# One table of offsets and steps for the due times of a four-layer graph kernel

**Trace summary.** How to read it: one execution, slowest core, us unless ns; L and a number is a source line. 1 busy time by engine, 2 the same in 40 slices (tenths; PEclk the granted TensorE clock), 3 DMA queues, 4 the chain that set the end, 5 groups by cost and what they waited for, 6 DMA issues and landing times. The chain is left out here.

```text
span 2063.0 us, 30466 instructions
## 1 busy us (share of the span) xinstructions
PE 1735.1 (84%) x10360; PEld 667.7 (32%) x10360; DVE 1624.6 (79%) x2811; ACT 1168.7 (57%) x2115; POOL 586.8 (28%) x413
## 2 busy tenths in 40 slices
PE   3466788878889988998899988998799989998777
PEld 1022432423243423533253323433143425322212
DVE  5999899789988898879978898879977785365261
ACT  4100234325765567555765567455755696697585
POOL 6000145313430254104430344114420451253000
PEclk8678899979999999999999999999999999999859
DMA  7564443154314522253305521353214311400210
GB/s 277 192 212 143 123 134 102 32 177 135 112 37 144 158 93 72 90 178 114 107 32 159 167 95 51 111 162 108 93 32 136 106 31 48 132 26 17 78 36 11
DMA packets 144952, 219.81 MB, mean 107 GB/s; under 512 B 10080, under 2 KB 86368, under 8 KB 144800
## 3 DMA queue, kind: packets, MB, share of 16 engines
q1 hardware_dynamic: 143648, 213.68, 33.4%
q10 hardware_dynamic: 1152, 4.19, 0.5%
HBM read 177.61 MB, written 40.11 MB: 106 GB/s over the span
## 5 line engine op out<-in xcount | busy, mean ns | idle before, releaser
L1106 DVE SCALAR_TENSOR_TENSOR ring<-rho,cj,edges 128x1024 f32<-128x1024 f32 x512 | 699.0, 1410 | 114.4 <-PE psX L1430 52.3
L1020 ACT ACTIVATE pair<-psX 128x512 f32<-128x512 f32 x1024 | 542.5, 605 | 263.2 <-PE psX L1469 262.7
L858 POOL TENSOR_SCALAR pair<-pair 128x1024 f32<-128x1024 f32 x256 | 325.7, 1284 | 613.4 <-ACT pair L1020 612.9
L1468 PE MATMUL psX<-qs,ks 96*128 96x512 f16 (+1 forms) x1024 | 399.4, 390 | 35.6 <-DVE chunk L1324 14.6
L1469 PE MATMUL psX<-absent,identb 128*128 128x512 fp8e4 x1024 | 397.1, 388 | 0.0
L1375 PE MATMUL psX<-ring,vp 128*32 128x512 f32 x2048 | 282.6, 675 | 100.4 <-DVE ring L1106 80.1
L1296 DVE CUSTOM_DVE_ANT_0 psX<-psX,absrow 128x1024 f32<-128x1024 f32 x256 | 309.5, 1234 | 50.7 <-PE psX L1452 50.1
L993 ACT ACTIVATE psX<-psX,mcol 128x1024 f32<-128x1024 f32 x256 | 278.3, 1088 | 111.2 <-DVE mcol L1296 110.5
L1494 PE MATMUL psX<-pair,vals 128*32 128x512 f32 x2048 | 280.0, 614 | 4.0 <-ACT den_log L1031 2.3
L868 POOL TENSOR_TENSOR U<-U,chunk 128x512 f32<-128x512 f32 x112 | 170.7, 1524 | 284.0 <-DVE chunk L1324 283.8
L1468 PEld LDWEIGHTS psX<-qs,ks 96*128 96x128 f16 (+1 forms) x1024 | 100.8, 98 | 382.6 <-issue 180.7
(11 more groups left out here) (127 smaller groups left out, 1496.5 us busy)
## 6 DMA issues: line engine op xcount, KB each, us to landing
edges<-edge_d SPq DMA_DIRECT2D x128, 512.0 KB, 3.3
rho<-rows_d SPq DMA_DIRECT2D x64, 512.0 KB, 5.4
absrow<-absent_d SPq DMA_DIRECT2D x64, 256.0 KB, 2.6
xb<-xs_d SPq DMA_DIRECT2D x32, 512.0 KB, 4.4
parts_d<-hilo SPq DMA_DIRECT2D x32, 512.0 KB, 5.0
xs_d<-xb SPq DMA_DIRECT2D x24, 512.0 KB, 3.2
qs<-parts_d SPq DMA_DIRECT2D x48, 256.0 KB, 4.0
ks<-parts_d SPq DMA_DIRECT2D x48, 256.0 KB, 3.9
```

Source lines behind the costliest of these rows:

```text
L858: nc.gpsimd.tensor_scalar(tile, tile, math.exp(CLIP), math.exp(-CLIP), ALU.min, ALU.max).then_inc(s_clip, 1)
L1020: nc.scalar.activation(pair[:, 2 * (m % 2) + h // 2, (h % 2) * HALF:(h % 2 + 1) * HALF], slot(use), ACT.Exp)\
L1106: nc.vector.scalar_tensor_tensor(g_buf(stage), rho_buf(("rho", b, h)), cj[:, b % 2, jt, h:h + 1], edges[:, e % EDGES, :], ALU.max, ALU.mul ...
L1468: mm(o, ks[l][0:n_rows, h, jt * P:(jt + 1) * P], qs[l][0:n_rows, h, cols], start=True, stop=False)
```

**Old kernel.**

| what | before |
|---|---|
| median of three runs | 2066.66 us |
| the profiled execution | 2064.86 us |
| its span | 2063.0 us |
| TensorE (PE) busy | 1735.1 us (84%) |
| VectorE (DVE) busy | 1624.6 us (79%) |
| ScalarE (ACT) busy | 1168.7 us (57%) |
| GpSimd (POOL) busy | 586.8 us (28%) |
| mean granted TensorE clock | 0.933 of full speed |

**Computes.**

```python
# layer 0: 8 heads, layer 1: one head; additive scores, leaky ReLU, mask by adj
e = leaky_relu(e_src[..., :, None] + e_dst[..., None, :], slope)     # layer 0 adds beta * log(adj + eps)
x = layernorm(x + (softmax(where(adj > 0, e, -inf)) @ x_proj) @ W_out.T)   # layer 0
x = layernorm(x + relu(softmax(where(adj > 0, e1, -1e9)) @ (x @ W)))       # layer 1
# layer 2: 4 heads, softmax within each chunk of 128 keys, summed over 8 chunks
s = where(mask == 0, -10, clip(q @ k.T / sqrt(32), -10, 10))
x = layernorm(x + layernorm_affine(x + sum_j(softmax_c(s_j) @ v_j) @ Wo.T + bo))
# layer 3: 4 heads, softmax over all 1024 keys
x = layernorm(x + softmax(where(adj == 0, -inf, q @ k.T / sqrt(32))) @ v @ wo.T + bo)
```

**Change tried.** All due times come from one table: a slot of 228.31 us per batch, offsets of five stages in it, and steps between tiles and units. The orders of the shared buffers, which were written out slot by slot, are now sorted by these due times; the wait of U3 is taken from such an order too. Core of the diff:

```diff
-SLOT = 215.0
+SLOT = 228.31
+ONE_AT = 217.0
+TWO_AT = 432.85
+MAXIMA_AT = 660.59
+THREE_AT = 767.27
+TILE_STEP = 2.63
+L1_STEP = 2.86
+TWO_STEP = 6.11
+THREE_STEP = 7.84
...
+class Times:
+    def __init__(self, b):
+        self.tiles = b * SLOT
+        self.one = b * SLOT + ONE_AT
+        self.two = b * SLOT + TWO_AT
+        self.maxima = b * SLOT + MAXIMA_AT
+        self.three = b * SLOT + THREE_AT
+    def tile(self, g, jt, q):
+        return self.tiles + 2.0 + TILE_STEP * (32 * g + 4 * jt + q)
+    def tile1(self, u):
+        return self.one + L1_STEP * u + 40.0
+    def unit(self, layer, i):
+        return self.two + TWO_STEP * i if layer == 2 else self.three + THREE_STEP * i
+    def project(self, layer):
+        return {1: self.one + 12.0, 2: self.one + 72.0, 3: self.two + 17 * TWO_STEP + 24.0}[layer]
...
-            for g in range(2):
-                if n < B:
-                    self.tiles += [(("mul", n, g, jt, q), ("gmm", n, g, jt)) for jt in range(NT) for q in range(4)]
...
-                if g == 0 and one:
-                    self.tiles += [(("l1", n - 1, u), ("l1mm", n - 1, u)) for u in range(8)]
...
+                tiles += [(at.tile(g, jt, q), (("mul", b, g, jt, q), ("gmm", b, g, jt))) for jt in range(NT) for q in range(4)]
...
+            tiles += [(at.tile1(u), (("l1", b, u), ("l1mm", b, u))) for u in range(8)]
+            rows.append((at.project(1) + 8.0, (("rho1", b), ("l1", b, 7))))
...
-        return n * SLOT + (2.0 + 12.0 * jt + 3.0 * q if g == 0 else 127.0 + 12.0 * jt + 3.0 * q)
...
-            t, half = t0 + 100.0 + 2.5 * u + 3.0 * (u // 4), u // 4
+            t, half = at.tile1(u), u // 4
...
-            main_unit(t0 + 4.0 + 7.0 * i, 2, b, i)
+            main_unit(at.unit(2, i), 2, b, i)
...
-        t0 = (b + 3) * SLOT
-        project(t0 + 0.5, 3, b)
+        project(at.project(3), 3, b)
+        t0 = at.maxima
...
-                t = t0 + 20.0 + 2.8 * (4 * it + h)
+                t = t0 + 2.8 * (4 * it + h)
...
-            main_unit(t0 + 118.0 + 6.5 * i, 3, b, i)
+            main_unit(at.unit(3, i), 3, b, i)
```

More of the change, by code:

```diff
@@ L62, in width, with load @@
     return 1 if stage[0] in ONE_BANK else 2
+class Times:
[13 more added lines that the diff above has]
+        return {1: self.one + 12.0, 2: self.one + 72.0, 3: self.two + 17 * TWO_STEP + 24.0}[layer]
+    def load(self, s):
+        return {0: self.one - 15.0, 1: self.one + 35.0, 2: self.two + 51.0, 5: self.two + 52.0, 3: self.three + 67.0}[s]
@@ L65 @@
 class Sequences:
     def __init__(self, B):
[L69 to L78, removed]
-            for g in range(2):
-                if n < B:
-                    self.tiles += [(("mul", n, g, jt, q), ("gmm", n, g, jt)) for jt in range(NT) for q in range(4)]
-                    self.row_uses += [(("rho", n, 4 * g + q), ("mul", n, g, NT - 1, q)) for q in range(4)]
-                    self.edges += [(n, g, jt) for jt in range(NT)]
-                    self.u0.append((("gev", n, g), ("ut", n, g)))
-                if g == 0 and one:
-                    self.tiles += [(("l1", n - 1, u), ("l1mm", n - 1, u)) for u in range(8)]
[L87 to L99, removed]
@@ new lines, in __init__ @@
+        self.at = [Times(b) for b in range(B)]
+        units, tiles, rows, u0, lds, xts, u3, edges, absents = [], [], [], [], {0: [], 1: [], 2: []}, [], [], [], []
+        for b, at in enumerate(self.at):
+            units += [(at.unit(layer, i), (layer, b, i)) for layer in (2, 3) for i in range(2 * NT)]
+            for g in range(2):
+                tiles += [(at.tile(g, jt, q), (("mul", b, g, jt, q), ("gmm", b, g, jt))) for jt in range(NT) for q in range(4)]
+                rows += [(at.tile(g, 0, q), (("rho", b, 4 * g + q), ("mul", b, g, NT - 1, q))) for q in range(4)]
+                edges += [(at.tile(g, jt, 0), (b, g, jt)) for jt in range(NT)]
+                u0.append((at.tile(g, NT - 1, 3) + 3.0, (("gev", b, g), ("ut", b, g))))
+                u0.append((at.tile1(4 * g + 3) + 3.0, (("gev1", b, g), ("xadd1", b, g))))
+            u0.append((at.one, (("htc", b), ("wout", b))))
+            tiles += [(at.tile1(u), (("l1", b, u), ("l1mm", b, u))) for u in range(8)]
+            rows.append((at.project(1) + 8.0, (("rho1", b), ("l1", b, 7))))
+            for s, i in X_OF.items():
+                if s != 4:
+                    lds[i].append((at.load(s), ("ld", b, s)))
+            xts += [(at.project(layer), (layer, b)) for layer in (1, 2, 3)]
+            u3 += [(at.project(1) + 9.0, ("vm1", b)), (at.unit(3, NT), ("u3", b))]
+            absents += [(at.maxima + 11.2 * it, (b, it)) for it in range(NT)]
@@ L100, in __init__, with in_time @@
+        def in_time(items):
+            return [item for _, item in sorted(items)]
+        self.units, self.tiles, self.row_uses, self.u0 = in_time(units), in_time(tiles), in_time(rows), in_time(u0)
+        self.lds, self.xts = {i: in_time(q) for i, q in lds.items()}, in_time(xts)
+        self.u3s, self.edges, self.absents = in_time(u3), in_time(edges), in_time(absents)
+        self.stacks = [x for x in self.xts if x[0] > 1]
         self.drains = [u for u in self.units if u[0] == 2]
@@ L104, in __init__, with u3_freed_by @@
         self.row_no = {t: i for i, (t, _) in enumerate(self.row_uses)}
+    def u3_freed_by(self, name, b):
+        i = self.u3s.index((name, b))
+        if not i:
+            return None
+        older, b = self.u3s[i - 1]
+        return ("l1mm", b, 7) if older == "vm1" else ("out", 3, b)
     def tile_freed_by(self, stage):
@@ L193, in project @@
                 step(t1 + 2.0, ("wg1", b, half), ("dm1", b, half), ("top1", b, 1), when(b, "l1mm", b - 1, 7))
-                step(t1 + 3.0, ("vm1", b, half), ("wg1", b, half), when(b >= 3, "out", 3, b - 3))
+                step(t1 + 3.0, ("vm1", b, half), ("wg1", b, half), seq.u3_freed_by("vm1", b))
             return
@@ L234, in main_unit @@
             if jt == NT - 1:
-                step(t + 6.0, ("u3", b, half), ("av", 3, b, i), when(half == 0 and b + 2 < B, "l1mm", b + 2, 7),
-                     when(half == 0 and b, "out", 3, b - 1))
-    def gat_due(n, g, jt, q):
-        return n * SLOT + (2.0 + 12.0 * jt + 3.0 * q if g == 0 else 127.0 + 12.0 * jt + 3.0 * q)
-    for b in range(B):
-        t = b * SLOT - 90.0
+                step(t + 6.0, ("u3", b, half), ("av", 3, b, i), seq.u3_freed_by("u3", b) if half == 0 else None)
+    for b, at in enumerate(seq.at):
+        t = at.tiles - 90.0
         step(t, ("gx", b), when(b, "tops", b - 1), when(b, "val", b - 1, 0), when(b, "val", b - 1, 1))
@@ L251, in stages @@
         for g in range(2):
-            t = b * SLOT - 65.0 if g == 0 else b * SLOT + 45.0
+            t = at.tiles - 65.0 if g == 0 else at.tiles + 45.0
             use(t, ("val", b, g), ("vp", b, g), ("gx", b))
@@ L259, in stages @@
                 stage = ("rho", b, 4 * g + q)
-                step(gat_due(b, g, 0, q) - 8.0, stage, ("rowd", b), seq.row_freed_by(stage))
+                step(at.tile(g, 0, q) - 8.0, stage, ("rowd", b), seq.row_freed_by(stage))
             for jt in range(NT):
-                t = gat_due(b, g, jt, 0)
+                t = at.tile(g, jt, 0)
                 older = seq.edge_before((b, g, jt))
@@ L267, in stages @@
                     older = (jt, q - 1) if q else (jt - 1, 3)
-                    step(t + 3.0 * q + 1.5, stage, ("rho", b, 4 * g + q), ("wg", b, g), ("edge", b, g, jt),
+                    step(at.tile(g, jt, q) + 1.5, stage, ("rho", b, 4 * g + q), ("wg", b, g), ("edge", b, g, jt),
                          seq.tile_freed_by(stage), when(older > (0, -1), "mul", b, g, *older))
-                step(t + 12.0, ("gmm", b, g, jt), ("mul", b, g, jt, 3), ("vp", b, g),
+                step(t + 4 * TILE_STEP, ("gmm", b, g, jt), ("mul", b, g, jt, 3), ("vp", b, g),
                      when(jt, "gmm", b, g, jt - 1))
@@ L275, in stages @@
             step(t + 17.0, ("hn", b, g), ("ut", b, g), when(b and g == 0, "ht", b - 1))
[L277 to L286, removed]
+        t0 = at.one
+        step(at.load(0), ("ld", b, 0), *seq.x_freed_by(("ld", b, 0)))
+        use(t0, ("ht", b), ("htc", b), ("hn", b, 0), ("hn", b, 1))
+        step(t0 + 1.0, ("htc", b), ("ht", b), seq.u0_freed_by(("htc", b)))
+        use(t0 + 2.0, ("wout", b), ("xadd", b, 0), ("htc", b))
+        step(t0 + 4.0, ("xadd", b, 0), ("wout", b), ("ld", b, 0))
+        layer_norm(t0 + 5.0, b, 0, ("xadd", b, 0))
+        step(t0 + 11.0, ("st", b, 0), ("norm", b, 0))
+        project(at.project(1), 1, b)
+        step(at.load(1), ("ld", b, 1), ("st", b, 0), *seq.x_freed_by(("ld", b, 1)))
         for u in range(8):
-            t, half = t0 + 100.0 + 2.5 * u + 3.0 * (u // 4), u // 4
+            t, half = at.tile1(u), u // 4
             step(t, ("l1", b, u), ("pres", NT - 1), ("rho1", b), ("wg1", b, 0), ("wg1", b, 1), seq.tile_freed_by(("l1", b, u)),
@@ L296, in stages @@
```

(41 more changed lines are left out.)

**Estimate beforehand.** Work stays at 1735 us of TensorE and 1625 us of VectorE, so only idle time can change. 2067 less 18 (layer 2 sooner), 20 (steady state) and 0 (tail) gives about 2029 us, range 1980 to 2078.

**After the run.** New time over old: 0.9941, so faster.

The changed kernel took 2054.19 us (median of five runs, 2046.41 to 2056.79) against 2064.57 us of the kernel before (five runs, 2061.04 to 2066.74). The ratio over all runs is 0.9941 with a 95% interval of 0.9919 to 0.9963: 12 us faster, between 8 and 17 us (the two medians differ by 10 us). The profiled execution took 2056.79 us, the slowest of its five, with a span of 2055.0 us; before it was 2064.86 us with a span of 2063.0 us. So the pair of traces shows 8 us of the 12.

What follows compares the result with a forecast made beforehand.

Steps and rivals of the forecast that it cites:

- "I take 18 us" from layer 2 starting sooner: First batch, where TensorE starves: layer 2 can begin about 20 us sooner, of which 18 us were taken as gain.
- The first link of it: First batch: layer-1 tiles go ahead of 14 layer-0 tiles, about 20 us of VectorE, so layer 2 begins sooner.
- The price: From 100 to 500 us: the sooner start was valued by TensorE's idle time, about 100 us in all; 18 us taken.
- 20 us, "a sixth" of the steady idle time: Steady state: of some 120 us of idle, a sixth, 20 us, would be won.
- Evenly spaced tiles should let units fill TensorE better: Steady state: the reason given for winning 20 us of some 120 us of idle.
- The tail is a chain of its own that the table hardly shortens: 0: End of the kernel, where TensorE idles another 35 us after 1900 us: no gain claimed, 0.
- The way to the other side: PSUM: layer-1 and layer-0 accumulators together leave units four banks instead of six; near 2097 us; chance of slower 0.25.

**Why the prediction was half wrong.**

The kernel became 12 us faster (ratio 0.9941, 0.9919 to 0.9963) where 38 us were forecast. The direction held, the size did not.

**Main cause of what was measured.** The steady part became shorter, and the start of the pipeline gave back about half of that. From the first layer-3 score of batch 0 to that of batch 4 the changed kernel took 906.6 us instead of 922.4, 16 us less. It reached the first of these scores 7.4 us later than the kernel before, lost 3.2 us between batches 4 and 6 and gained 2.9 us in the tail: 8 us in the pair of traces, 12 us in the timed runs. With the last batch's layer-3 projection put back behind the layer-3 units of batch 6, so that the tail is as long as before, the changed kernel still took 0.9954 of the time before, 9.5 us less (6 to 14).

The new table has this gain as a whole, and two of its parts do not have it alone. In the old table, layer 1 interleaved took 2072.1 us, and with an even row of tiles besides 2081.5 us. In the new table, tiles due in two blocks took 2096.9 us, and layer 1 put back behind the whole first half of the tiles 2083.8 us, in part for a wait of 32.8 us that this edit itself brought in. All four are slower than the kernel before (2065 to 2068 us).

**"I take 18 us" from layer 2 starting sooner: wrong, also in sign.** This is the step that failed most: the start lost 7 us. The first link of it held: layer-1 matmuls of the first batch start at 185.8 us instead of 201.5, layer-2 scores at 237.2 us instead of 249.6. But the last of these scores came at 394.6 us instead of 384.2, and the first layer-3 score at 615.5 us instead of 608.1. VectorE stood 10.29 us for a `rho` load between the two halves of tiles, where before layer-1 tiles ran from 198.1 to 210.8 us while the loads were on their way. Then it ran 27 layer-0 tiles, 34 us, without draining a unit, and beside them GpSimd took 24.95 us for four clips of the units, against 1.04 us for one in the median.

The price was also asked of the wrong engine. With the units of that batch due 130 us earlier the scores ended 43 us sooner, at 351.7 us, and the kernel took 2057.2 us, no less than the change. What the first batch won, the second lost: its layer 0 was done at 326.4 us instead of 293.6, and the first layer-3 score came at 629.9 us. In the changed kernel VectorE is 85 to 92% busy in each 100 us from 100 to 500 us, so tiles put behind layer 1 are owed later by the same engine.

The notes, the Trainium skill, say on the page "TensorE: Matmul & The Clock Gate", section "Architectural detail: the array is 16× 32×32, not 1× 128×128", that VectorE's queue is strictly first in, first out. The trace agrees as far as it goes: the weighted sums of the first two units were done by 255.5 us, and their drains ran at 284.0 and 284.6 us, behind the tiles that stand ahead of them in the list.

**20 us, "a sixth" of the steady idle time: about the right size, in part by luck.** Four steady batches gained 15.8 us in the pair of traces. The traces of two more kernels with the same due times there, the one with the projection put back and the one with the first batch's layer 2 early, gained 20.0 and 25.4 us. But TensorE's idle time in them fell by 8.2 us only (89.2 to 81.0 us); the rest is that its matmuls there were busy 825.6 us instead of 833.2, although over the whole kernel busy time hardly moved (1733.1 instead of 1735.1 us). "Evenly spaced tiles should let units fill TensorE better" was an argument without a price from any row. Even tiles added to the interleaving in the old table took VectorE's waits for ring buffers to 3.5 us and left the four batches at 922.2 us; VectorE then stood 84.9 us at the add behind layer 0's output matmul. In the changed kernel these waits fell in the four batches from 51.8 to 7.4 us, while waits for the value projection (19.6 us), for row tops and for transposes appeared, so that VectorE's idle time went from 117.0 to 111.3 us only.

**"The tail is a chain of its own that the table hardly shortens: 0": wrong by 3 to 5 us.** The last batch's query and key matmuls were due behind the last layer-3 scores of the batch before, and the stacking DMA left 9.7 us after that score; after, 1.8 us. The projection's matmuls moved in among the units, so not all of this is a gain. In the kernel before, the early due time alone was worth 5 us (0.9974, 0.9958 to 0.9991). In the changed kernel the tail is 66.0 us long, and 69.4 us with the projection put back; the timed difference, 2054.2 against 2056.0 us, is not clear of noise. The old and the new due time of that stage stood in the diff, and the chain of waits showed it between the last score and the DMA.

**The way to the other side** (two accumulators holding four PSUM banks) did not decide: the kernel is faster. Interleaving alone does cost 5 us, with 73.4 us of VectorE's waits for layer-0 matmuls to free the ring, before 14.3 us. Whether PSUM banks hold these matmuls up was not tested.

**What stays open.** Which part of the table makes the steady batches shorter. In one trace each, the four batches took 897 to 907 us with the new due times, 918 to 924 us in the old table with or without interleaved layer 1 and even tiles, 942 us in the new table with layer 1 put back and 934 us with tiles in two blocks. The slot alone, and layers 2 and 3 alone, were not retimed. Single executions of the changed kernel differ by 10 us (2046 to 2057), so the smaller terms are less certain. The later start shows in two traces each: the first layer-3 score came at 608.1 and 609.4 us with the old due times and at 615.5 and 614.5 us with the new ones. The 3.2 us between batches 4 and 6 are those of one pair.

**What to carry to other kernels.**

In a kernel whose engines follow fixed lists and two of them are nearly full, a better order trades one wait for another: here 44 us of one wait went in four steady batches, and VectorE's idle time fell by 6 us. Price an order by the idle time of the fuller engines over a whole batch, not by the wait that it removes, and test parts of a timetable together, since each alone may be slower than none. Compare two orders between equal points of the work: by batches the steady part gained 16 us and the start lost 7, which stretches of equal microseconds did not show. Look at the tail by itself: there one stage due after work that it does not need is a gain that can be read from the chain of waits and had with one line.

**What was not expected of the hardware.**

The spread between executions follows the granted TensorE clock only in part. Of the changed kernel's five, the slowest (span 2055.0 us) had a clock of 0.937 and the fastest (2044.6 us) one of 0.929. But of 31 executions of the kernel before on one chip, the 12 with a clock of 0.935 or more took 2062.1 us on average, and the 11 below 0.93 took 2067.2 us.

The same VectorE instruction took another time in another order: the 128 layer-1 tile operations of 128x512 took 975 ns each before and 858 ns after. The traces show what goes with it (spans on GpSimd are rough). Where GpSimd worked during more than 0.3 of such an operation, it took 1176 ns before (69 of them) and 1100 ns after (42); the others took 740 ns in both. Layer-0 tiles of 128x1024 show the same: 1851 and 1687 ns beside GpSimd, 1278 and 1275 ns without. So here the order of the stages also changed how long VectorE's instructions took. That GpSimd is the cause fits these rows, but no run changed its work alone.
